# Expert attention: the pieces of other batches placed one a turn and cut where the engine changes

## The diff under test

- The pieces of other batches are drawn inside each turn, one a turn, from the first turn of the batch on (in the last batch from its thirteenth). The prelude of the next batch comes first, then the feed-forward of the batch before.
- A layer norm is four pieces: statistics (VectorE), root (ScalarE), scale (VectorE), output (ScalarE). In the feed-forward the transposes of the next quarter stand in the piece of the quarter before.
- The reciprocal of the softmax sums is one piece of 128 columns a turn over four turns instead of two in each of two turns, and the gated output projection starts two turns later.
- The gates of a pair's values are fetched at the start of a turn, ahead of the output weights, whose load moves to the fourth turn of a pair. In the first batch the queries and keys of the first pairs come three pieces later in the list, and the first gates right behind the prelude.
- The output accumulator OUTT is doubled, the spilled norm has three places in DRAM instead of two, and the waits that guard them go one batch further back.

```diff
--- before.py
+++ after.py
@@ -737,7 +737,7 @@
         self.GS = [sb(f"GS{u}", [128, L], BF16) for u in range(2)]
         self.GV = sb("GV", [128, 8, NT, 16])
         self.XN = sb("XN", [128, NT, 128])
-        self.OUTT, self.TA = sb("OUTT", [128, L]), sb("TA", [128, 2, L])
+        self.OUTT, self.TA = [sb(f"OUTT{u}", [128, L]) for u in range(2)], sb("TA", [128, 2, L])
         self.OR = [sb(f"OR{u}", [128, 2, 512]) for u in range(2)]
         self.OT = [sb(f"OT{u}", [128, 512]) for u in range(2)]
         self.OG = [sb(f"OG{u}", [128, 2, 512]) for u in range(2)]
@@ -750,7 +750,7 @@
         self.YV, self.VP = c.XTB[:, 2 * L:3 * L], c.XTB[:, 3 * L:4 * L]
         self.P = [self.TMP[:, u * 1024:(u + 1) * 1024] for u in range(4)]
         dram = lambda name, shape, dt: nc.dram_tensor(name, shape, dt, kind="Internal").ap()
-        self.xn_d, self.gv_d = dram("s_xn", (2, 128, L), F32), dram("s_gv", (2, 128, 8, 128), F32)
+        self.xn_d, self.gv_d = dram("s_xn", (3, 128, L), F32), dram("s_gv", (2, 128, 8, 128), F32)
         self.gt_d = dram("s_gt", (2, 3, 128, L), BF16)
         self.HF = self.GV[:, :, :, :].rearrange("p j t e -> p (j t e)").rearrange("p (f n) -> p f n", f=4)
         WF = self.GT[:, :, :].rearrange("p a n -> p (a n)").bitcast(F32)
@@ -780,8 +780,10 @@
         self.out = out
         out.extend([("weights_q", 0, 0), ("weights_v", 0, 0)])
         for q, _ in enumerate(self.prelude(0)):
-            if 2 <= q < 6:
-                self.qk((q - 2) // 2, q % 2)
+            if 5 <= q < 9:
+                self.qk((q - 5) // 2, (q - 5) % 2)
+        out.append(("gates_of", 0, 0))
+        out.append(("gates_first", 0))
         for _ in self.v(0):
             pass
         self.due, rows, vs = [], self.rows(), chain(*(self.v(k) for k in range(1, 8 * NB)))
@@ -789,72 +791,78 @@
             next(rows)
         out.extend(self.due)
         self.due.clear()
-        tail = self.BCAST + 4 + 1
-        for m in range(64 * NB + tail - 4):
-            b, j, d = m // 64, m // 8 % 8, m % 8
-            if b < NB and j == d == 0:
-                ahead = chain(self.ffn(b - 1) if b > 0 else iter(()),
-                              self.prelude(b + 1) if b + 1 < NB else iter(()))
-            if b < NB and j == 7 and d == 0:
+        for m in range(64 * NB + self.BCAST + 1):
+            b = m // 64
+            if b < NB and m % 64 == 0:
+                ahead = chain(self.prelude(b + 1) if b + 1 < NB else iter(()), self.ffn(b - 1) if b > 0 else iter(()))
+            if m % 64 == 56:
                 for _ in ahead:
                     pass
-            self.turn(m, rows, vs)
-            if b < NB and (b == 0 or j > 0):
-                for _ in range(3 if j == 1 and d == 0 else 2 if d % 4 == 3 else 1):
-                    next(ahead, None)
+            self.turn(m, rows, vs, ahead)
         for _ in self.ffn(NB - 1):
             pass
         return out
 
     LEAD = 4
-    SUMS, BCAST = 5, 7
-
-    def turn(self, m, rows, vs):
+    SUMS, BCAST = 5, 9
+
+    def turn(self, m, rows, vs, ahead):
+
 
 
 
         out, (b, j), d = self.out, self.pair(m // 8), m % 8
+        part = lambda late: ((m - late) // 4, (m - late) % 4)
+        due = lambda late: 0 <= (m - late) // 4 < 16 * NB
         if b < NB:
-            if d == 0:
+            if d == 0 and m // 8 + 1 < 8 * NB:
+                out.append(("gates_of", *self.pair(m // 8 + 1)))
+            if d == 3:
                 out.append(("out_weights", b, j))
             out.extend(("col", b, j, i // 8, i % 8) for i in (2 * d, 2 * d + 1))
             next(rows, None)
             next(rows, None)
-        h, e = (m - self.BCAST) // 4, (m - self.BCAST) % 4
-        if 0 <= h < 16 * NB:
+        if due(self.BCAST):
+            h, e = part(self.BCAST)
             out.append(("bcast", *self.of_half(h), e))
-        h, x = (m - self.SUMS) // 4, (m - self.SUMS) % 4
-        if 0 <= h < 16 * NB and x == 1:
-            out.extend(("recip", *self.of_half(h), i) for i in (2, 3))
         if 0 < m <= 64 * NB:
             k, d0 = (m - 1) // 8, (m - 1) % 8
             for i in (2 * d0, 2 * d0 + 1):
                 out.append(("values", *self.pair(k), i // 8, i % 8))
                 if i % 8 == 7:
                     out.append(("keep", *self.pair(k), i // 8))
-        if 0 <= h < 16 * NB and x == 0:
+        h, x = part(self.SUMS)
+        if due(self.SUMS) and x == 0:
             out.append(("sums", *self.of_half(h)))
         if d in (0, 2):
             self.qk(m // 8 + 2, d // 2)
-        ho, eo = (m - self.BCAST - 1) // 4, (m - self.BCAST - 1) % 4
-        if 0 <= ho < 16 * NB:
+        if due(self.BCAST + 1):
+            ho, eo = part(self.BCAST + 1)
             out.append(("onto", *self.of_half(ho), eo))
             if eo == 3:
                 out.append(("collect", *self.of_half(ho)))
+        if m < 64 * NB and (b + 1 < NB or m % 64 > 11):
+            next(ahead, None)
         out.extend(self.due)
         self.due.clear()
         next(vs, None)
-        if 0 <= h < 16 * NB and x == 0:
-            out.extend(("recip", *self.of_half(h), i) for i in (0, 1))
+        if due(self.SUMS):
+            out.append(("recip", *self.of_half(h), x))
+
     def wide(self, b):
         return 4 if b == 0 else 2
 
+    def norm_pieces(self, kind, b):
+
+        for k in (kind, kind + "_root", kind + "_scale", kind + "_out"):
+            self.out.append((k, b))
+            if k == "norm_out":
+                self.out.append(("spill", b))
+            yield
+
     def prelude(self, b):
         out, n = self.out, self.wide(b)
-        out.append(("norm", b))
-        yield
-        out.extend([("norm_b", b), ("spill", b)])
-        yield
+        yield from self.norm_pieces("norm", b)
         out.append(("rows", b))
         yield
         for r in range(2):
@@ -881,9 +889,6 @@
     def v(self, k):
         b, j = self.pair(k)
         if b < NB:
-            self.out.append(("gates_of", b, j))
-            if k == 0:
-                self.out.append(("gates_first", b))
             for t in range(NT):
                 self.out.append(("v", b, j, t))
                 if t == 7 and k + 1 < 8 * NB:
@@ -903,18 +908,26 @@
 
     def ffn(self, b):
         out = self.out
-        out.append(("f_load", b))
-        yield
-        for kind in ("f_t", "f_ln1", "f_ln1b", "f_aff"):
+        for kind in ("f_load", "f_t"):
             out.append((kind, b))
             yield
+        yield from self.norm_pieces("f_ln1", b)
+        out.append(("f_aff", b))
+        yield
+        out.append(("f_rows", b, 0))
+        yield
         for q in range(4):
-            for kind in ("f_rows", "f_up", "f_down"):
-                out.append((kind, b, q))
-                yield
-        for kind in ("f_b2", "f_ln2", "f_ln2b", "f_end"):
-            out.append((kind, b))
+            out.append(("f_up", b, q))
+            if q < 3:
+                out.append(("f_rows", b, q + 1))
             yield
+            out.append(("f_down", b, q))
+            yield
+        out.append(("f_b2", b))
+        yield
+        yield from self.norm_pieces("f_ln2", b)
+        out.append(("f_end", b))
+        yield
 
 
 
@@ -939,9 +952,9 @@
             kind, b = step[0], step[1]
             if kind == "spill":
                 sp.wait_ge(self.ln_out, self.ln(("norm", b)))
-                if b > 1:
-                    sp.wait_ge(self.xn_in, 16 * (b - 1))
-                sp.dma_start(self.xn_d[b % 2], self.f).then_inc(self.spill_out, 16)
+                if b > 2:
+                    sp.wait_ge(self.xn_in, 16 * (b - 2))
+                sp.dma_start(self.xn_d[b % 3], self.f).then_inc(self.spill_out, 16)
             elif kind == "gate_store":
                 if b > 1:
                     sp.wait_ge(self.gs_in, 96 * 8 * (b - 1))
@@ -1002,18 +1015,18 @@
                         sp.dma_start(self.GS[j % 2][at:at + 16, :],
                                      self.gt_d[b % 2, p, 16 * j:16 * j + 16, :]).then_inc(self.gs_in, 16)
             elif kind == "f_load":
-                if b + 1 < NB:
-                    sp.wait_ge(self.gates_out, 48 * (b + 2))
-                    r.filled(sp, ("gate_t", b + 1, 1))
-                    sp.wait_ge(self.top_done, self.tops(b + 1))
-                    sp.wait_ge(self.gv_out, 16 * (b + 2))
+                if b + 2 < NB:
+                    sp.wait_ge(self.gates_out, 48 * (b + 3))
+                    r.filled(sp, ("gate_t", b + 2, 1))
+                    sp.wait_ge(self.top_done, self.tops(b + 2))
+                    sp.wait_ge(self.gv_out, 16 * (b + 3))
                 elif b > 0:
                     sp.wait_ge(self.aff_done, 2 * b)
                     r.filled(sp, ("f_down", b - 1, 3))
                 sp.dma_start(self.WF1, W["s_w1"]).then_inc(self.wf_in, 16)
                 sp.dma_start(self.WF2, W["s_w2"]).then_inc(self.wf_in, 16)
                 sp.wait_ge(self.spill_out, 16 * (b + 1))
```

(38 more changed lines are left out.)

## The computation

```python
def _moe_attn(x, Wq, Wk, Wv, Wo, Wsel_v, Wsel_o):        # H=16 heads, P=64, E=8 experts, K=2
    q = _rope(jnp.einsum('bsd,hdp->bhsp', x, Wq))
    k = _rope(jnp.einsum('bsd,hdp->bhsp', x, Wk))
    gv = _gate(x, Wsel_v)                                # sigmoid, the top 2 of 8 kept
    v = jnp.einsum('bsd,bhse,hedp->bhsp', x, gv, Wv)
    att = jax.nn.softmax(jnp.einsum('bhsp,bhtp->bhst', q, k) / np.sqrt(P), axis=-1)
    o = jnp.einsum('bhst,bhtp->bhsp', att, v)
    go = _gate(x, Wsel_o)
    return jnp.einsum('bhsp,bhse,hepd->bsd', o, go, Wo)
src = _layernorm(x)
src = _ln(src + _moe_attn(src, ...), ln1_g, ln1_b)
src = _ln(src + jax.nn.relu(src @ W1 + b1) @ W2 + b2, ln2_g, ln2_b)
x = x + src
...
```

## The kernel as it stood

| | before |
|---|---|
| measured time, median (lowest to highest) | 6670.12 us (6668.4 to 6671.33) |
| the profiled execution: its own time, span in the trace | 6673.8 us, 6672.0 us |
| mean granted TensorE clock | 0.927 |
| busy share of the span: TensorE, VectorE, ScalarE, GpSimd | 83%, 64%, 37%, 37% |
| first norm output of the expert attention, last one | 1299.9 us, 4483.0 us |

### Its profile

The page is one execution under the profiler, slowest core; times in us unless marked ns, Lnnn a source line. Parts: engine busy times, 40 slices in busy tenths (PEclk is TensorE's granted clock), DMA queues, the critical chain, the costliest instruction groups (busy, mean ns, idle before and its releaser), DMA issues. The chain is left out here.

```text
span 6672.0 us, 72567 instructions
## 1 busy us (share of the span) xinstructions
PE 5567.1 (83%) x25739; PEld 2287.6 (34%) x25776; DVE 4261.6 (64%) x4740; ACT 2490.4 (37%) x2863; POOL 2460.7 (37%) x1151
## 2 busy tenths in 40 slices
PE   6787777668999989998899999964888877777999
PEld 2233333223333333333333333322333211212676
DVE  4666677767667657765577656646676778773221
ACT  4444444212222222222222222221555566666332
POOL 3666666626555445554465445430000000000000
PEclk8988898879999999999899999985999899999999
DMA  2222222200100000001001100002111101000000
GB/s 78 93 95 86 83 90 95 91 26 22 32 24 24 21 25 22 25 24 30 16 24 32 28 15 24 20 22 61 40 35 33 30 21 20 20 11 22 6 1 13
DMA packets 114962, 247.35 MB, mean 37 GB/s; under 512 B 27564, under 2 KB 48308, under 8 KB 114324
## 3 DMA queue, kind: packets, MB, share of 16 engines
q1 hardware_dynamic: 114616, 242.71, 12.7%
HBM read 200.81 MB, written 23.86 MB: 34 GB/s over the span
## 5 line engine op out<-in xcount | busy, mean ns | idle before, releaser
L2084 DVE TENSOR_REDUCE n_MX<-ps 128x2 f32<-128x1024 f32 (+1 forms) x896 | 979.3, 1109 | 300.4 <-PE ps L1847 218.7
L1534 POOL TENSOR_TENSOR s_PA<-s_PA,s_TMP 128x1024 f32<-128x1024 f32 x384 | 905.7, 2359 | 634.5 <-ACT s_TMP L1255 606.3
L1956 ACT ACTIVATE n_P<-ps 128x1024 f32<-128x1024 f32 (+2 forms) x896 | 804.8, 936 | 472.3 <-PE ps L1865 248.0
L1255 ACT ACTIVATE s_TMP<-ps 128x1024 f32<-128x1024 f32 x512 | 521.2, 1025 | 1035.4 <-PE ps L1115 1025.0
L1386 DVE TENSOR_REDUCE s_MX<-ps 128x2 f32<-128x1024 f32 x512 | 602.3, 1216 | 250.3 <-PE ps L1098 248.9
L673 POOL TENSOR_TENSOR m_PR<-m_HH,m_CS 128x1024 f32<-128x1024 f32 x256 | 605.1, 2376 | 394.4 <-DVE m_HH L635 164.2
L1098 PE MATMUL ps<-s_QF 64*128 64x512 f32 x2048 | 520.7, 621 | 156.6 <-ACT s_TMP L1255 96.7
L1378 DVE TENSOR_TENSOR XTB<-ps,s_GVJ 128x1024 f32<-128x1024 f32 x256 | 313.1, 1223 | 451.5 <-PE ps L1089 342.2
L1111 PE MATMUL ps<-s_QF 64*128 64x512 f32 x2048 | 557.0, 621 | 16.2 <-DMA s_M<-s_MS 8.4
L472 PE MATMUL ps<-m_PR,ident 128*128 128x512 f32 x1024 | 540.7, 662 | 12.2 <-POOL m_PR L673 11.5
L1891 PE MATMUL ps<-n_P,n_VA 128*32 128x512 f32 (+3 forms) x3584 | 527.8, 587 | 11.9 <-ACT n_P L1956 11.8
(11 more groups left out here) (309 smaller groups left out, 7383.0 us busy)
## 6 DMA issues: line engine op xcount, KB each, us to landing
m_CS<-m_rows_c SPq DMA_DIRECT2D x128, 512.0 KB, 3.9
m_BS<-m_rows_c SPq DMA_DIRECT2D x80, 512.0 KB, 4.9
s_WV<-in_s_v SPq DMA_DIRECT2D x32, 512.0 KB, 3.6
s_TA<-XTB SPq DMA_DIRECT2D x256, 64.0 KB, 2.3
s_WO<-in_s_o SPq DMA_DIRECT2D x32, 512.0 KB, 4.7
n_parts<-n_PT SPq DMA_DIRECT2D x16, 768.0 KB, 3.3
n_QS<-n_parts SPq DMA_DIRECT2D x192, 64.0 KB
n_KS<-n_parts SPq DMA_DIRECT2D x192, 64.0 KB
```

The source lines that it names most:

```text
L1255: s.activation(self.P[g % 4], ps, ACT.Exp).then_inc(*r.take(step))
L1534: g.tensor_tensor(PA, PA, P, ALU.add).then_inc(self.add_done, 1)
L1956: s.activation(self.P[(32 * n + 8 * hp + t) % 3][q][:, :, lo:512], ps.rearrange("p (h n) -> p h n", h=2)[:, :, lo:512], ACT.Exp, scale=sca ...
L2084: v.tensor_reduce(self.MX[:, q, :, hp, t], ps.rearrange("p (h n) -> p h n", h=2)[:, :, 0:width], AX.X, ALU.max).then_inc(*r.take(step))
```

## Expected

TensorE was taken as the bound. About 55% of a 240 us ceiling, 130 us, plus perhaps 5 us for gate fetches and last feed-forward transposes gave 6670 - 135 = 6535 us, range 6460 to 6605.

## On the chip

Change in run time: -3.8%.

The changed kernel takes 6416.18 us (median of 4 runs, 6412.89 to 6430.64); the kernel before, on the same chip, takes 6670.28 us (6668.4 to 6671.33). The ratio is 0.9624, 95% interval 0.9607 to 0.964, a gain of 254 us. The profiled executions have spans of 6672.0 and 6411.1 us, 261 us apart. All medians are of undisturbed executions: one execution of the kernel before with its pieces inside the turn took 15318.79 us at a granted clock of 0.352 and is left out.

What follows compares the result with a forecast made beforehand.

Steps and rivals of the forecast that it cites:

- the ceiling of 240 us: Expert attention where norms, gates and feed-forward pieces mix in: most that could return, 163 us TensorE idle plus about 75 us clock.
- 163 us of TensorE idle time: TensorE idling beyond the steady share in four mixed stretches between 1420 and 4175 us: some 42, 46, 50 and 25 us.
- the steady idle of about 2%: TensorE's idle share in the undisturbed stretch, 2672 to 3006 us, busy 325.9 of 334 us: nothing to be gained there.
- the earlier gate fetch and the last feed-forward: VectorE's 106.8 us of gate waits mostly hidden behind TensorE; with the last feed-forward's transposes pulled ahead, perhaps 5 us gained.
- The share of the ceiling that comes back, 55%: Mixed stretches of the expert attention: about 55% of the 240 us expected back, 130 us.
- 4 us of hole for each of nine norms: Norm work that stays, VectorE statistics and 8 ScalarE activations in one turn, can outlast the PSUM slots, say 4 us each.
- small holes of the top-2 search and the feed-forward: Mixed turns: top-2 and feed-forward pieces were said to leave small TensorE holes, with no size given.
- The cause named, the two-piece norms: Nine layer norms cause most loss: ScalarE waits 82.2 us for variance, 90.8 us for scale; these 173 us should mostly vanish.
- the term of the clock: TensorE's clock falls after the holes, means 0.92 to 0.97: at most 95 us, about 75 us less what was idle anyway.
- two short turns once: Gated output projection: its later broadcast adds two short turns once; no time was given.
- The rival on the slow side: Pieces before values work fill slot ring or SyncE's queue, 1 us in some 180 mixed turns: about 6690 us; slower 0.05.

## Afterwards

### Why the prediction was right in direction and too small

The direction and the place were right: the gain lies in the expert attention, where work of other batches is mixed into the turns. The forecast was 135 us, 6535 us with a range down to 6460 us; measured were 254 us, 6416 us. In the profiled executions the span is 261 us shorter: 174 us less TensorE idle time in the mixed stage (217.1 to 42.7 us; from 1420 us to 74 us ahead of the expert attention's last norm output), 72 us less busy time for the same instructions at a higher granted clock, and 15 us behind the stage.

**The main cause.** Each engine goes through one list of steps in order, and three PSUM slots bind TensorE to it, so a wait of ScalarE or VectorE for another engine within a piece becomes a hole in TensorE once the slots are full. Before, TensorE stood 96.7 us for score tiles that ScalarE had not taken and 45.7 us for VectorE's gated-value product; after, 1.1 and 27.1 us. The change takes these waits off TensorE by spacing: steps of one piece on different engines, and pieces that need each other, lie a turn apart, and a piece stands ahead of the turn's long VectorE work instead of behind it. No single part does it. Put back alone in the changed kernel, two pieces in every fourth turn cost 55 us of the gain, the piece at the turn's end 39 us, the norms in two pieces 22 us. Put alone into the kernel before, the place inside the turn gained 92 us, the norms in four pieces 74, the early gate fetch 32 and one piece a turn 30; the four together, with two pieces still in every eighth turn, 186 us, not their sum of 228. That they partly hide the same waits is likely, not shown apart from the rate. The Trainium skill, "TensorE: Matmul & The Clock Gate", in its section "Architectural detail", says that the queues of ScalarE and VectorE are strictly first in, first out. The trace agrees: score tiles lay ready while ScalarE stood 11.18 us at a square root.

**The step that failed first: the ceiling of 240 us.** The forecast took 163 us of TensorE idle time and 75 us of clock as all that could come back; the stage alone gave 246 us. (At the 2.4% that the undisturbed stretch shows, 8.1 of 334 us, the same sum gives 152 us of idle time, not 163.) It left out the steady idle of about 2% outside the norms and gates, as nothing to be gained, and gave the earlier gate fetch and the last feed-forward 5 us together. But the steady idle was itself a wait: once a pair VectorE stood 3.5 us for gates that were fetched after the output weights, and TensorE stood 1.4 us behind it; in the undisturbed stretch itself (2672 to 3006 us) this wait is 5.3 us in four times. With the fetch alone moved, the kernel before gained 32 us. That VectorE's 106.8 us of waits for these gates were mostly hidden behind TensorE was wrong; the trace had TensorE's side of the wait, 45.7 us in all behind this one product. A busy share of 98% said where the bound was, not that the last 2% had no cause.

**The share of the ceiling that comes back, 55%, was the largest miss, and the step that makes the forecast wrong.** It kept back some 110 us: 4 us of hole for each of nine norms, and for the rest small holes of the top-2 search and the feed-forward without a sum. Measured, nearly everything came back. The eight norm outputs in a turn of their own take 3.2 us (at 2492.9 us) and TensorE does not stand beside them; the whole mixed stage keeps 42.7 us of idle time, of which 1.1 us are waits for exponentials and 27.1 us for the gated-value product, and with the old reciprocals it is 23.3 us. Norm work itself is cheap; only its waits were dear.

**The cause named, the two-piece norms, was only a part.** ScalarE's 173 us of waits in nine norms were taken as one cause. They did vanish, but in the changed kernel with the norms left in two pieces the same waits are 77 us and cost TensorE little. The likely reason is that a piece drawn before the gated values finds VectorE less far behind: with the piece put back to the turn's end, even norms in four pieces hold ScalarE for 33 us again. Cutting the norms alone took 93 us of these waits away and gained 74 us. The two or three pieces that shared a turn got no price of their own. What they cost are chains across engines, such as VectorE's part of one piece of the top-2 search behind GpSimd's part of the one before, with holes of 6 to 10 us.

**Near: the term of the clock.** At most 95 us, about 75 us after what was idle, was forecast for a full recovery; 72 us were measured in the stage, where all but 43 us of the idle time did go. The Trainium skill, "TensorE: Matmul & The Clock Gate", in "Terms" and "Part 1: The HAM clock gate", gives two levels, 2.4 and 1.2 GHz, and puts the penalty at half of the time spent at the lower one. The trace agrees in size: by that, as an estimate from the rounded means, clocks of 0.97 over 2989 us and 0.99 over 2743 us are penalties of 90 and 27 us, some 62 us apart.

**Missed: a part that costs time.** The projection two turns later was priced at two short turns once, and the reciprocals spread over four turns at nothing, without a reason. With them put back the changed kernel takes 6383.21 us, a gain of 293.6 instead of 254.1 us: spread out, the last reciprocal ends directly ahead of its consumer, and VectorE then stands up to 3.6 us for GpSimd's product (62.2 us in 28 waits, none of which is there with the old reciprocals). Which of the two, the spread or the start, is to blame was not tried apart.

**The rival on the slow side,** pieces ahead of the values work holding up the ring or SyncE's queue by 1 us a turn, did not come: that place is what gained most alone, 92 us. Its sum was off as well, as 1 us in each of 180 turns on top of 6535 us is 6715 us, not 6690.

**Open.** Between the four local parts together (gain 185.7 us) and the changed kernel with the old reciprocals (293.6 us) lie 108 us (103 us between the spans). In the traces 68 us of it are idle time and 20 us busy time of the stage, and 15 us lie behind it. The first two fit the turns that still held two pieces. The changed list thins these out by merged feed-forward pieces and by a start in a batch's first turn instead of its ninth, and it takes the prelude first; none of these three was tried by itself. The 15 us behind the stage appear in every kernel built on the changed list (2173 to 2178 us from the last norm output to the end, against 2184 to 2193 us) and are TensorE's busy time: it is 1717 to 1723 us there for the same 12720 matmuls, against 1732 to 1739 us, with a mean clock of 0.91 to 0.92 against 0.91. Why the same matmuls go faster there is not settled.

### What to carry to other kernels

When one ordered list drives several engines through a few shared buffers, space side work so that each piece asks of every engine only what was finished a turn ago: no two dependent pieces in one turn, the side piece ahead of the turn's longest work on the engine that it needs, and a full turn between a producer chain's last step and its first consumer. Price a side piece by its cross-engine waits, not by its work, and read what TensorE waits for even where it is 98% busy. Test the parts of such a change one by one, in both directions: here one of them cost 40 us while the whole gained 254 us.

### What was not expected of the hardware

A VectorE comparison with both operands in SBUF, a 128x512 tile and a 128x64 one that is repeated (the `TENSOR_TENSOR` of the top-2 search, L1327), 0.69 us as a rule, took 2.82 us at 2214.68 us, while GpSimd was in a pair of 128x1024 sums (4.85 us from 2212.10 us). In the kernel before the same operation ranges from 0.69 to 1.85 and 2.25 us. The trace of the changed kernel has it 48 times: the 32 that ran beside no GpSimd operation took 0.69 us each, and the 16 that overlapped a sum of GpSimd took 0.90 to 2.83 us, nine of them ending 0.55 us after the sums they overlapped. The maximum just ahead of it (L1325), which reads one tile, took 0.67 to 0.69 us in all 48, though in 30 of them GpSimd was busy beside it for a part or the whole of that time. The Trainium skill, "GPSIMD Engine Reference", in its specifications, says that GpSimd shares its SBUF interfaces with VectorE and that VectorE instructions with two SBUF inputs contend there; the trace agrees, though no kernel was run to isolate it.
